# Second-layer filter weights loaded in two transfers, and a group matrix made on the chip

**Profile.** The page is one execution under the profiler, slowest core; times in us unless marked ns, Lnnn a source line. Parts: engine busy times, 40 slices in busy tenths (PEclk is TensorE's granted clock), DMA queues, the critical chain, the costliest instruction groups (busy, mean ns, idle before and its releaser), DMA issues.

```text
span 656.1 us, 8861 instructions; the slowest of 8 cores (650.2 to 656.1 us)
## 1 busy us (share of the span) xinstructions
PE 611.0 (93%) x3244; PEld 517.7 (79%) x3244; DVE 445.3 (68%) x613; ACT 384.5 (59%) x597; POOL 143.4 (22%) x151
## 2 busy tenths in 40 slices
PE   1899999999999999999999999999899848899996
PEld 0688999888887787878788887878688647799985
DVE  3872323553358888888888878866758738886775
ACT  1342222223268989999898998898520217564861
POOL 4410000000030033213302220110734137424015
PEclk9898999999999999999999999999899877899999
DMA  8435999452369484486458447000620131020122
GB/s 228 140 103 169 277 284 259 144 177 107 118 170 246 69 186 121 76 178 159 91 125 186 124 71 160 17 16 19 211 66 1 28 104 37 27 72 26 56 80 97
DMA packets 73930, 79.13 MB, mean 121 GB/s; under 512 B 34412, under 2 KB 56700, under 8 KB 73760
## 3 DMA queue, kind: packets, MB, share of 16 engines
q1 hardware_dynamic: 72016, 73.14, 42.0%
q0 software_dynamic: 1872, 5.43, 3.0%
HBM read 52.26 MB, written 26.29 MB: 120 GB/s over the span
## 4 chain that ended last, share of the span: by engine, by line
PE 82%; DVE 8%; DMA 6%; issue 2%; ACT 2%; SPq 1%; POOLq 0%; POOL 0%; ACTq 0%
PE a_ps L539 15%; PE a_ps L542 8%; PE a_ps_m L189 7%; PE a_ps L229 7%; PE a_ps L654 7%; PE a_ps L230 7%; PE a_ps L655 7%; PE a_ps L656 7%; PE f_ps_i L1211 4%; PE f_ps_b L1192 3%; PE p_ps L992 3%; DMA f_late<-in_di 3%; PE f_ps_a L1174 2%; PE f_ps_f L1156 2%; DMA x<-in_same 2%
## 5 line engine op out<-in xcount | busy, mean ns | idle before, releaser
L218 DVE TENSOR_REDUCE a_mx<-a_ps_m 128x1 fp32r<-128x1024 f32 x96 | 117.4, 1223 | 35.9 <-PE a_ps_m L189 35.9
L257 DVE TENSOR_TENSOR a_pl<-x,xt 128x1024 fp32r<-128x1024 f32 x96 | 117.4, 1223 | 13.5 <-ACT xt L248 13.4
L240 ACT ACTIVATE x<-a_ps 128x1024 f32<-128x1024 f32 x96 | 97.9, 1020 | 19.6 <-PE a_ps L230 17.1
L248 ACT ACTIVATE xt<-x 128x1024 fp32r<-128x1024 f32 x96 | 101.7, 1060 | 2.8
L539 PE MATMUL a_ps<-vd,xt 128*128 128x512 f32 x288 | 92.1, 402 | 1.1 <-POOL rb L348 1.1
L229 PE MATMUL a_ps<-a_q,a_k 128*128 128x512 f32 x192 | 76.1, 396 | 0.0
L654 PE MATMUL a_ps<-xt,vd 128*128 128x512 f32 x192 | 75.8, 395 | 0.2 <-ACT x L276 0.2
L230 PE MATMUL a_ps<-a_q,a_k 128*128 128x512 f32 x192 | 75.7, 394 | 0.0
L655 PE MATMUL a_ps<-a_pl,vd 128*128 128x512 f32 x192 | 75.5, 393 | 0.0
L656 PE MATMUL a_ps<-xt,vd 128*128 128x512 f32 x192 | 75.4, 392 | 0.0
L539 PEld LDWEIGHTS a_ps<-vd,xt 128*128 128x128 f32 x288 | 55.8, 195 | 13.2 <-POOL rb L348 1.2
(11 more groups left out here) (168 smaller groups left out, 1094.6 us busy)
## 6 DMA issues: line engine op xcount, KB each, us to landing
qk_scr<-x SPq DMA_DIRECT2D x24, 512.0 KB, 2.8
a_q<-qk_scr SPq DMA_DIRECT2D x36, 256.0 KB, 6.4
a_k<-qk_scr SPq DMA_DIRECT2D x36, 256.0 KB, 7.3
wp<-in_L_conv_w_qkv SPq DMA_DIRECT2D x9, 768.0 KB, 7.2
v_scr<-x SPq DMA_DIRECT2D x24, 256.0 KB, 4.3
vd<-v_scr SPq DMA_DIRECT2D x12, 512.0 KB, 9.0
w_scr<-xt POOLq DMA_DIRECT2D x8, 509.2 KB, 6.9
o_raw<-in_x SPq DMA_DIRECT2D x6, 512.0 KB, 12.0
```

The source lines that it names most:

```text
L218: dve.reduce_max(att.mx[:, r, c:c + 1], att.ps_m[:, :], axis=AX.X).then_inc(att.max_read, 1)
L240: act.activation(att.prob[:, s % RP, :], att.ps_s[:, s % RS, :], ACT.Exp, scale=1 / math.sqrt(D)).then_inc(att.exp_done, 1)
L248: act.activation(att.ph[:, s % RP, :], att.prob[:, s % RP, :], ACT.Copy).then_inc(att.hi_done, 1)
L257: dve.tensor_tensor(att.pl[:, w, :], att.prob[:, w, :], f(att.ph[:, w, :]), ALU.subtract).then_inc(att.lo_done, 1)
```

**Starting point.**

| what | value |
|---|---|
| time, median of 3 runs | 655.59 us (653.75 to 657.55) |
| the profiled execution's own time | 657.94 us |
| its span (slowest core, core 0) | 656.1 us |
| spans of the other cores | 650.2 to 655.2 us |
| PE, DVE, ACT, POOL busy | 93%, 68%, 59%, 22% of the span |
| chain that ended last: PE, DVE, DMA | 82%, 8%, 6% |
| in that chain: transfer of the inverse table (`f_late<-in_di`) | 3% |
| in that chain: transfer of the group matrix (`x<-in_same`) | 2% |
| `f_late<-in_di`, 1152.0 KB, issue to landing | 18.3 us |
| `x<-in_same`, 448.0 KB, issue to landing | 10.9 us |

**Task.**

```python
# layer 0: attention over the 1024 pixels, 12 heads of 64, on the group-normalised input
x = x + attention(_gn(x))          # qkv = t @ w_qkv + b_qkv; softmax; @ w_proj + b_proj
# layer 1: a filter in the frequency domain, 8 blocks of 96 channels, own weights per block
xf = jnp.fft.rfft2(_gn(x), norm='ortho')
h  = complex_mul(xf, w1) + b1
h  = h * (jnp.sqrt(hr*hr + hi*hi + 1e-08) > 0.01)
y  = complex_mul(h, w2) + b2
x  = x + jnp.fft.irfft2(y, norm='ortho')
# _gn: 32 groups of 24 channels, mean and variance over a group's channels and pixels
```

**Modification.** The second layer's weights of a block, 97 rows, are loaded in two transfers, of 96 rows and of 1 row, and TensorE waits for both. The `same` matrices are no longer loaded (448 KB): a table of 16x384 numbers is loaded ahead of the input, ScalarE copies it to float32r, TensorE makes the seven matrices as its products, and ScalarE copies them out of PSUM.

```diff
@@ qkv_stage @@
-        table = mem.x1[:, 4, 0:len(SAME_PAIRS) * P].rearrange("p (i n) -> p i n", n=P)
+        member, member_r = mem.x1[0:GROUPS, 4, 0:QT * P], mem.rb[0:GROUPS, CT - 1, 0:QT * P]
...
+        ps_same = ps[:, 0:2, :].rearrange("p b n -> p (b n)")[:, 0:len(SAME_PAIRS) * P]
...
@@ qkv_stage, sync @@
+            sp.dma_start(member, member_in).then_inc(member_loaded, 16)
             for t in range(CT):
                 if t == QT:
-                    sp.dma_start(table[:, :, :], same_in).then_inc(table_loaded, 16)
                     load_w(sp, 0)
                 sp.dma_start(xs[:, t, :], x[t * P:(t + 1) * P, :]).then_inc(x_loaded[t], 16)
@@ qkv_stage, scalar @@
-            act.wait_ge(table_loaded, 16)
-            act.activation(same[:, :, :], table[:, :, :], ACT.Copy).then_inc(same_set, 1)
+            act.wait_ge(member_loaded, 16)
+            act.activation(member_r, member, ACT.Copy).then_inc(member_set, 1)
+            act.wait_ge(same_mm, 1)
+            act.activation(same[:, :, :], ps_same.rearrange("p (i n) -> p i n", n=P), ACT.Copy).then_inc(same_set, 1)
             split_weights(0)
@@ qkv_stage, tensor @@
+            pe.wait_ge(member_set, 1)
+            for i, (a, b) in enumerate(SAME_PAIRS):
+                mm = pe.matmul(ps_same[:, i * P:(i + 1) * P], member_r[:, a * P:(a + 1) * P], member_r[:, b * P:(b + 1) * P],
+                               start=True, stop=True)
+            mm.then_inc(same_mm, 1)
             pe.wait_ge(same_set, 1)
             groups[0].tensor_2(pe)
@@ filter_stage, sync @@
             def load_w2(k, j):
                 sp.wait_ge(b_mm, after(k - 1, BI, BN * j + BN - 1))
-                dst = f(wt[:, j, :]).rearrange("p (a n) -> p a n", a=2)[:, :, W1C:FW]
-                sp.dma_start(dst, w_scr[k * QB + j].rearrange("p (a n) -> p a n", a=2)[:, :, W1C:FW]).then_inc(w2_loaded[j], 16)
+                for rows in (slice(0, BS), slice(BS, BS + 1)):
+                    dst = f(wt[rows, j, :]).rearrange("p (a n) -> p a n", a=2)[:, :, W1C:FW]
+                    sp.dma_start(dst, w_scr[k * QB + j, rows].rearrange("p (a n) -> p a n", a=2)[:, :, W1C:FW]).then_inc(w2_loaded[j], 16)
@@ filter_stage, tensor @@
-                    pe.wait_ge(w2_loaded[j], 16 * (k + 1))
+                    pe.wait_ge(w2_loaded[j], 32 * (k + 1))
@@ constants @@
-    same = np.zeros([P, len(SAME_PAIRS), P], np.float32)
-    for i, (a, b) in enumerate(SAME_PAIRS):
-        ga, gb = (a * P + np.arange(P)) // GROUP, (b * P + np.arange(P)) // GROUP
-        same[:, i, :] = ga[:, None] == gb[None, :]
+    member = (np.arange(GROUPS)[:, None] == np.arange(QT * P)[None, :] // GROUP).astype(np.float32)
```

More of the change, by code:

```diff
@@ L35 @@
 GROUP = C // 32
+GROUPS = C // 2 // GROUP
 NBLK = 8
@@ L281, in v_constants, with qkv_stage @@
     pool.memset(f(att.v[:, r, :, 3, :]), 0.0).then_inc(att.consts_set, 1)
-def qkv_stage(nc, block, sem, mem, x, w_qkv, b_qkv, same, ident, identr, same_in, ident_in, att, qk_scr, v_scr):
+def qkv_stage(nc, block, sem, mem, x, w_qkv, b_qkv, same, ident, identr, member_in, ident_in, att, qk_scr, v_scr):
     CW = 2 * P
@@ L319, in qkv_stage @@
         ps_g = ps[:, BANKS - 1, :]
+        ps_same = ps[:, 0:2, :].rearrange("p b n -> p (b n)")[:, 0:len(SAME_PAIRS) * P]
         x_loaded = [sem(f"q_x_loaded{t}") for t in range(CT)]
         w_loaded = [sem(f"q_w_loaded{r}") for r in range(2)]
-        same_set, table_loaded, const_loaded, bias_loaded = sem("q_same_set"), sem("q_table_loaded"), sem("q_const_loaded"), sem("q_bias_loaded")
+        same_set, const_loaded, bias_loaded = sem("q_same_set"), sem("q_const_loaded"), sem("q_bias_loaded")
+        member_loaded, member_set, same_mm = sem("q_member_loaded"), sem("q_member_set"), sem("q_same_mm")
         bn_done, agg_done = sem("q_bn_done"), sem("q_agg_done")
@@ L1428, in _, with build @@
                         low_half(k, t, par)
-def build(nc, x, w_qkv, b_qkv, w_proj, b_proj, w1, b1, w2, b2, same_in, ident_in, df_in, di_in, out):
+def build(nc, x, w_qkv, b_qkv, w_proj, b_proj, w1, b1, w2, b2, member_in, ident_in, df_in, di_in, out):
     xv = x.rearrange("c h w -> c (h w)")
@@ L1501, in build @@
                     att.ps_o = att.ps[:, 4:6, :].rearrange("p h n -> p (h n)")
-                    qkv_stage(nc, block, sem, mem, xv, w_qkv, b_qkv, same, ident, identr, same_in, ident_in, att, qk_scr, v_scr)
+                    qkv_stage(nc, block, sem, mem, xv, w_qkv, b_qkv, same, ident, identr, member_in, ident_in, att, qk_scr, v_scr)
                     attend_stage(nc, block, sem, mem, identr, att, w_proj, b_proj, b_qkv[2 * C:3 * C], w1, w2, b2, qk_scr, v_scr, den_scr, den_t, rec_t, rec_scr,
@@ L1536, in constants @@
                 di[at:at + REST, KCH - 1], di[at + 32:at + 32 + REST, KCH - 1] = ire[rest], iim[rest]
-    return {"same": same, "ident": np.eye(P, dtype=np.float32), "df": df, "di": di}
+    return {"member": member, "ident": np.eye(P, dtype=np.float32), "df": df, "di": di}
 CORES = 8
```

**Forecast.** The filter stage was taken as bound by a slow 97-row transfer delaying the inverse table; 655.6 - 10 (wait) - 0.5 (start) = 645.0 us, range 641.5 to 649.0, with clock gain and folding cost cancelling.

**Effect.**

| | before | changed |
|---|---|---|
| median time, 4 runs each | 654.96 us | 648.25 us |
| span of the profiled execution (slowest core) | 656.1 us | 646.7 us (core 6) |
| spans of all cores | 650.2 to 656.1 us | 634.1 to 646.7 us |

The account below looks back on a forecast made before the run.

Parts of the forecast that it names:

- a single DMA engine was the bottleneck, because of the 97 rows: Filter stage: the 291 KB, 97-row transfer takes 12 us through one engine, the inverse table queues behind; 96 rows land in 3.8 us.
- about 10 of the 11.7 us of waiting go: Filter stage: ScalarE's 11.71 us wait for the inverse table shrinks by about 10 us, the table landing near 532 us.
- 8 us from the table's issue to its landing: Filter stage: 1152 KB at 278 GB/s is 4.2 us, plus some backlog, estimated at 8 us.
- TensorE avoids the half clock of the gap: Filter stage: TensorE fell to 0.50 clock while waiting and then avoids it; taken to cancel against GpSimd's folding, no size given.
- the price of GpSimd's folding beside VectorE: Filter stage: folding done partly in the gap now runs beside VectorE; taken to cancel the clock gain, no size given.
- the group matrix brings 0.5 us: Kernel start: the first average stops waiting for `same` (14.06 us, operand ready 13.50); 0.5 us counted, including traffic and an extra issue.

**Why the prediction was right, and where it was off.**

The main cause of the outcome is the 97-row transfer. Before, the second-layer weights of block 0, 97 rows and 291 KB, went over one of the core's 16 DMA engines at about 25 GB/s. The inverse transform's table, 1152 KB, was issued behind it, and its share on that engine queued; ScalarE waited 11.0 to 13.4 us for it on the eight cores, and TensorE behind ScalarE. With 96 rows in one transfer and 1 row in another the wait fell to 1.4 to 5.2 us, and 209 and then 284 GB/s flowed from the first load on. With this part alone the kernel took 0.9836 and, timed again, 0.9879 of the time before; with the group matrix alone 0.9973, and the wait stayed at 11.1 to 12.3 us.

- **That a single DMA engine was the bottleneck, because of the 97 rows: right.** On the slowest core before, from 525 us to the table's landing at 542 us, 24 to 30 GB/s flowed at a DMA share of 0.06 to 0.09 but for one slice of 5 us at 278 GB/s, and one engine of 16 is 0.0625. With the same rows as 53 and 44, also two transfers, the wait stood at 6.85 us on average, between the 12.1 of 97 rows and the 3.25 of 96 and 1, and a slice of 25 GB/s at a share of 0.06 came back. So it was not the number or the total size of the transfers.
- **That about 10 of the 11.7 us of waiting go: this step failed in its size.** The prediction took 8 us from the table's issue to its landing, an estimate with some backlog in it. (Its own figures, 523.8 + 0.7 + 8, give 532.5 us and 9.6 us of gain.) It measured 8.0 to 11.3 us, 9.7 on average, and 11.3 on the core that ended last, whose wait went from 11.71 us (the slowest core before) to 5.03, a gain of 6.7. The sum counted what was queued ahead of the table and left out what was issued behind it: once the table's issue is quick (0.35 us instead of 5.84), SyncE puts some 1300 KB of other weights out within 9 us. With these held back until the table had landed, it took 7.1 us and the wait fell to 0.9 us on average.
- **That TensorE avoids the half clock of the gap, and that this gain and the price of GpSimd's folding beside VectorE cancel: the first failed on most cores, the second held as a sum.** Within 12 us of the shortened wait the granted clock of a 5 us slice still fell, to between 0.50 and 0.75, on five of eight cores, 0.50 on the one that ended last. The mean filter stretch fell by 9.4 us and the mean wait by 8.9, so everything else together brought 0.5 us. What the clock gave back and what the folding took was not measured apart.
- **A later drop of the clock, which the sum did not name.** Before, every core ran below full clock once more between 555 and 580 us and lost 1.7 to 6.9 us of clock by it, 3.4 in the mean. In the changed kernel four of eight cores had such a drop, between 550 and 565 us, down to 0.50 in three of them and to 0.79 in the fourth, at 1.7 to 5.2 us each (one of the other four had a drop earlier, from 540 to 550 us, where VectorE is the limit); where TensorE is the limit each 5 us slice at 0.50 costs 2.5 us. These cores took 128.1 to 129.0 us from the first filter load to the end, the other four 124.0 to 125.8: 3.7 us apart in the mean. Their waits for the table, 4.0 and 2.5 us on average, can be part of it only: a core with a wait of 1.43 us and the drop took 128.7 us, one with 3.44 us and no drop 125.2. Each drop follows a stretch in which VectorE is busy nearly all the time and TensorE some 3 of 5 us, but three cores left such a stretch at full clock, so what decides is open. The core that ended last lost 3.4 us by it before and 3.4 us after. Where 2.4 us more of the wait were removed, the filter stretch became shorter by only 0.4 us, and the core that ended last had such a drop.
- **That the time counts the slowest core was not in the sum.** Timed on one chip, the mean of the cores' spans fell by 9.1 us, near the 10.5 forecast, and the slowest core's by 7.0, as the cores ended further apart: by 12.6 us in the profiled execution after, by 5.9 before. Of the 12.6 us between the first and the last core, 7.7 were there when the filter stage began and 4.9 arose in it; of the 5.9 before, 5.2 and 0.7. So drops that some cores have and others miss are one part of it, and another is that the four cores whose input tiles landed late began the filter stage at 512.0 to 517.8 us, the other four at 510.1 to 510.9; that the tiles are the reason was not tried.
- **That the group matrix brings 0.5 us: right in that it is small, and its size stays open.** It was worth 1.8 us by itself (0.9973, interval 0.9947 to 0.9998) and nothing beside the split (0.9881 with it, 0.9879 without). In the mean of the cores' spans it took off 1.9 us by itself, and beside the split it added 0.7. The first average did stop waiting for the matrix, but the first main product started 1.1 to 2.1 us earlier on four cores only; on three others it stayed within 0.5 us, and on the one that ended last it came 0.9 us later. On these other four cores, one of each neighbouring pair, the first input tile landed 6.7 to 7.5 us into the run, against 4.1 to 5.7 before. Why it lands later there was not tried.

So 645.0 us was forecast and 648.25 measured, a gain of 6.7 us where 10.5 were forecast. The mechanism was right. The term that was mis-sized is the wait: 6.7 us of it went on the core that ended last where 10 were forecast, and that core's filter stretch was 7.3 us shorter. The later drop of the clock is not part of this gap, since it cost 3.4 us before and after; four other cores were spared it and this one was not.

**What to carry to other kernels.**

Look at the DMA share: a stretch that stands near 0.06 at about 25 GB/s is one engine of 16, and a transfer issued behind it on the queue can wait for that engine's part, as the 1152 KB table did here. Check the row count of the slow transfer: 96 rows spread over the engines, 97 and 53 did not. A bias row glued to 96 rows of weights cost 12 us of waiting once, and a transfer of its own costs some 0.6 to 0.8 us of issue. When such a plug is pulled, estimate the next transfer's landing from all that the issuing engine will then have in flight, also what is issued after it, and expect the time of the slowest core to fall by less than the mean (7.0 against 9.1 us here) where late tiles and clock drops hit some cores and not others. Before calling a clock drop an effect of a change, look for it in the kernel before.

**What the runs showed of the hardware that was not expected.**

- A transfer's landing depends on what is issued after it on the same queue: 1152 KB took 9.7 us on average with some 1300 KB issued behind it and 7.1 us with nothing behind it. Whether the DMA engines or the memory that the cores share makes the difference is open, since all eight cores held their later loads back.
- A slow transfer on one engine also holds the issuing engine: SyncE's issue of the table took 5.84 us behind it, and its issue of the first-layer weights of block 3, a little later, 13.8 us.
- The granted clock fell to 0.50 also without a wait for a transfer: with the later loads held back, one core had waited only 0.44 us for the table, was held back by VectorE for a slice (TensorE busy 2.9 of 5 us), and then lost 6.3 us at clocks of 0.50, 0.50 and 0.74. Other cores left a slice with TensorE busy 2.9 of 5 us at full clock.
- Two neighbouring cores did not get their first input tile at the same time: in each of the four pairs one was early and one late, by 0.9 to 1.4 us before and by 2.1 to 3.0 us in the changed kernel.
